# Diagonal blocks and query matrix copied by VectorE, decay's copy moved to ScalarE, program order of the engines changed

### What does this kernel compute?

```python
xn = layernorm(x)
q, k, v = (silu(short_conv(xn @ w, taps)) for each)     # 16 heads of 128, 512 tokens, batch 2
gk   = -exp(A_log) * softplus(xn @ f_w1 @ f_w2 + dt_bias)
beta = sigmoid(xn @ b_w);  q, k = l2norm(q) * 128**-0.5, l2norm(k)
for t in range(T):                                      # per head, S is 128 x 128
    S = S * exp(g_t)[..., None]
    err = v_t - k_t @ S
    S = S + b_t * outer(k_t, err)
    o_t = q_t @ S
o = rmsnorm(o) * o_norm_w * sigmoid(xn @ g_w1 @ g_w2 + g_b2)
y = x + o @ o_w + ffn(xn)      # ffn: Hadamard-rotated, silu(gate) * up, down
```

### Which lines change?

GpSimd had made each full matrix with one multiplication: the 32 columns read four times over, times a 0/1 mask of the quads. Now GpSimd zeroes the four buffers once at the start, and VectorE copies the four diagonal 32-row quads into them, for every pair, with four copies for r_t and four for aq. The copy of the decay's last block, one GpSimd operation per pair, becomes a ScalarE activation. At the same time the order of the steps is changed in the first steps, the body and the last steps of GpSimd, TensorE, ScalarE and VectorE: the body is also cut elsewhere, so that the third level's scores and the second level's products of a pair move from the start of one body to the end of the body before it. The sizes of the matmuls, the loads and the arithmetic of all other steps stay. The core of the diff (GpSimd, then TensorE's body, ScalarE, VectorE's new functions and the start of its body):

```diff
-            pool.memset(zeroed, 0.0).then_inc(sem["zeroed"], 1)
+            for blank in (zeroed, r_t[0][:, :], r_t[1][:, :], aq[0][:, :], aq[1][:, :]):
+                pool.memset(blank, 0.0).then_inc(sem["zeroed"], 1)
...
-                pool.tensor_copy(a_heads[:, :, SEQ:], a_heads[:, :, OWN:SEQ]).then_inc(sem["scaled"], 1)
...
-            def spread_queries(g):
-
-                pool.wait_ge(sem["aq_ready"], (LEVELS + 1) * g + SMALL + 1)
-                wait(pool, sem["o_ready"], g - 1)
-                pool.tensor_tensor(aq[g % 2][:, :].rearrange("p (e n i) -> p e n i", e=PAIR, n=NQ),
-                                   aq_q[:, :].rearrange("p (e i) -> p e i", e=PAIR).unsqueeze(2)
-                                   .broadcast_to([P, PAIR, NQ, Q]),
-                                   quad_mask.unsqueeze(1).unsqueeze(3).broadcast_to([P, PAIR, NQ, Q]),
-                                   ALU.mult).then_inc(sem["aq_spread"], 1)
-
-            def spread_blocks(g):
-
-                wait(pool, sem["u_ready"], NCH * (g - 1))
-                pool.wait_ge(sem["r_updated"], step(g, SMALL - 1))
-                pool.tensor_tensor(r_t[g % 2][:, :].rearrange("p (c n i) -> p c n i", c=BLK, n=NQ),
-                                   r_q[:, :].rearrange("p (c i) -> p c i", c=BLK).unsqueeze(2)
-                                   .broadcast_to([P, BLK, NQ, Q]),
-                                   quad_mask.unsqueeze(1).unsqueeze(3).broadcast_to([P, BLK, NQ, Q]),
-                                   ALU.mult).then_inc(sem["r_spread"], 1)
-
...
             def body(b, m, s, f):
-                if m is not None:
+                if f is not None:
+                    output_root(f)
+                if m is not None:
+                    scale(m, 2)
+                    scale(m, 3)
+                    scale(m, 4)
                     scale(m, 5)
                     root(m)
-                    spread_queries(m)
                     scale(m, 6)
-                    spread_blocks(m)
                     scale(m, 7)
                 if b is not None:
                     first_scales(b)
-                if s is not None:
-                    output_root(s)
-                if b is not None:
                     scale(b, 1)
-                    scale(b, 2)
-                    scale(b, 3)
-                    scale(b, 4)
 
...
                 if s is not None:
                     r_product(s, 3)
+                    turn_v(s, 0)
                     scores(s, 5)
-                    turn_v(s, 0)
-                    turn_v(s, 1)
                     x_product(s, 4)
                 if b is not None:
                     project_g(b, 0)
                 if s is not None:
                     r_product(s, 4)
                     scores(s, 6)
+                    turn_v(s, 1)
                     x_product(s, 5)
+                if b is not None:
+                    project_g(b, 1)
+                if s is not None:
                     r_product(s, 5)
                 if b is not None:
                     project_k(b, 0)
                 if s is not None:
                     turn_half(s)
+                    turn_keys(s)
                     x_half(s)
                     r_half(s)
-                    turn_keys(s)
+                if b is not None:
+                    project_k(b, 1)
+                if s is not None:
                     scan_u(s, 0)
+                if m is not None:
+                    pair_scores(m)
+                    scores(m, 1)
+                if s is not None:
+                    scan_out(s, 0)
+                if m is not None:
+                    spread_c(m)
+                if s is not None:
+                    scan_state(s, 1)
                 if f is not None:
                     turn_o(f)
-                if b is not None:
-                    project_g(b, 1)
-                if m is not None:
-                    pair_scores(m)
-                if s is not None:
-                    scan_out(s, 0)
-                if m is not None:
-                    spread_c(m)
-                if s is not None:
-                    scan_state(s, 1)
-                if m is not None:
-                    scores(m, 1)
-                if b is not None:
-                    project_k(b, 1)
                 if m is not None:
                     project_v(m, 0)
                 if s is not None:
                     scan_u(s, 1)
                 if m is not None:
                     scores(m, 2)
+                if s is not None:
+                    scan_out(s, 1)
+                if m is not None:
                     x_product(m, 1)
                 if s is not None:
-                    scan_out(s, 1)
+                    scan_state(s, 2)
                 if b is not None:
                     project_q(b)
                 if s is not None:
-                    scan_state(s, 2)
+                    scan_u(s, 2)
+                if m is not None:
+                    r_product(m, 1)
                 if f is not None:
                     out_product(f)
...
+                act.activation(by_head(a_s[:, :])[:, :, SEQ:], by_head(a_s[:, :])[:, :, OWN:SEQ], ACT.Copy)\
+                   .then_inc(sem["a_ready"], 1)
 
...
                 dve.tensor_tensor(r, r, update, ALU.subtract).then_inc(sem["r_updated"], 1)
 
+            def spread_blocks(g):
+
+                wait(dve, sem["u_ready"], NCH * (g - 1))
+                if g < 2:
+                    dve.wait_ge(sem["zeroed"], 5)
+                dve.wait_ge(sem["r_updated"], step(g, SMALL - 1))
+                for n in range(NQ):
+                    last = dve.tensor_copy(by_chunk(r_t[g % 2][:, :])[quad(n), :, quad(n)],
+                                           r_q[quad(n), :].rearrange("p (c i) -> p c i", c=BLK))
+                last.then_inc(sem["r_spread"], 1)
+
+            def spread_queries(g):
+
+                dve.wait_ge(sem["aq_ready"], (LEVELS + 1) * g + SMALL + 1)
+                wait(dve, sem["o_ready"], g - 1)
+                if g < 2:
+                    dve.wait_ge(sem["zeroed"], 5)
+                for n in range(NQ):
+                    last = dve.tensor_copy(by_chunk(aq[g % 2][:, :])[quad(n), :, quad(n)],
+                                           aq_q[quad(n), :].rearrange("p (e i) -> p e i", e=PAIR))
+                last.then_inc(sem["aq_spread"], 1)
...
             def body(b, m, s, f):
-                if m is not None:
-                    products(m)
-                if s is not None:
-                    conv_v(s, 3)
-                if m is not None:
-                    turn_sums(m)
-                if s is not None:
-                    level_masks(s, 4)
-                    update_r(s, 3)
+                if s is not None:
+                    spread_queries(s)
+                if f is not None:
+                    gate(f)
+                if s is not None:
                     turn_r(s, 4)
                     scaled_v(s, 0)
+                if m is not None:
+                    turn_sums(m)
+                if s is not None:
                     level_masks(s, 5)
-                if f is not None:
-                    query_factors(f)
-                    gate(f)
-                if m is not None:
-                    key_sums(m)
-                if s is not None:
+                    query_factors(s)
                     update_r(s, 4)
+                    spread_blocks(s)
                     turn_r(s, 5)
+                    scaled_v(s, 1)
                     level_masks(s, 6)
                 if f is not None:
                     norm_sums(f)
-                if s is not None:
-                    scaled_v(s, 1)
                 if m is not None:
                     diagonal(m)
+                    pair_products(m)
```

More of the change, by code:

```diff
@@ L91, in scaled_count @@
 def scaled_count(level):
-    return 3 + 3 * level
+    return 2 + 3 * level
 def program(nc, io, sb, ps, names):
@@ L403, in first_steps @@
                 scale(0, 1)
+                root(0)
                 scale(0, 2)
@@ L786, in first_steps @@
             def first_steps():
+                project_k(0, 0)
                 low_rank(1)
-                project_k(0, 0)
                 project_k(0, 1)
+                low_rank(0)
                 project_q(0)
-                low_rank(0)
+                project_g(0, 0)
                 beta_logits()
-                project_g(0, 0)
                 project_g(0, 1)
+                project_g(1, 0)
                 sums_of_products(0)
-                project_g(1, 0)
-                project_g(1, 1)
+                project_k(1, 0)
                 pair_scores(0)
                 scores(0, 1)
-                project_k(1, 0)
+                project_g(1, 1)
                 project_k(1, 1)
-                spread_c(0)
                 scores(0, 2)
                 project_v(0, 0)
+                project_v(0, 1)
+                scores(0, 3)
+                spread_c(0)
                 project_q(1)
```

(178 more changed lines are left out.)

69 lines of the change are left out of this document (27 added, 42 removed).

### What does the profiler show before the change?

The page is one execution under the profiler, slowest core; times in us unless marked ns, Lnnn a source line. Parts: engine busy times, 40 slices in busy tenths (PEclk is TensorE's granted clock), DMA queues, the critical chain, the costliest instruction groups (busy, mean ns, idle before and its releaser), DMA issues. The chain is left out here.

```text
span 417.4 us, 19436 instructions; the slowest of 8 cores (410.0 to 417.4 us)
## 1 busy us (share of the span) xinstructions
PE 357.4 (86%) x8504; PEld 260.6 (62%) x8504; DVE 247.5 (59%) x630; ACT 204.6 (49%) x398; POOL 254.6 (61%) x233
## 2 busy tenths in 40 slices
PE   1737779998889888989999998988998979879986
PEld 1422446766666656567657766676656767668874
DVE  3066487358945884685477646784167746374273
ACT  2293555456654665465545645555446532242421
POOL 3008538894889487955885578656685588774000
PEclk9997965999999999995999699978699586985999
DMA  7202020000090004000300030002000020000200
GB/s 212 90 0 104 3 67 5 2 4 4 5 312 22 4 5 131 2 5 4 131 2 4 5 127 6 3 5 68 2 2 4 5 68 2 28 5 4 101 2 13
DMA packets 5412, 16.32 MB, mean 39 GB/s; under 512 B 848, under 2 KB 1744, under 8 KB 4944
## 3 DMA queue, kind: packets, MB, share of 16 engines
q1 hardware_dynamic: 4464, 14.48, 10.5%
q10 hardware_dynamic: 864, 0.60, 0.6%
HBM read 14.94 MB, written 0.13 MB: 36 GB/s over the span
## 5 line engine op out<-in xcount | busy, mean ns | idle before, releaser
L369 POOL TENSOR_TENSOR kq<-kq,level_matrices 128x640 f32<-128x640 f32 x48 | 67.9, 1414 | 65.8 <-PE ps L516 63.3
L373 POOL TENSOR_TENSOR k<-k,level_matrices 128x512 f32<-128x512 f32 x48 | 59.1, 1230 | 0.0
L486 PE MATMUL ps<-xnT,wa 128*128 128x131 f32 (+1 forms) x128 | 42.7, 472 | 1.5 <-ACTq L979 1.5
L1312 DVE SCALAR_TENSOR_TENSOR v<-level_matrices,wb,v 128x511 f32<-128x511 f32 (+2 forms) x48 | 41.5, 917 | 1.2 <-ACT level_matrices L977 1.2
L1312 DVE SCALAR_TENSOR_TENSOR k<-level_matrices,wa,k 128x511 f32<-128x511 f32 (+2 forms) x48 | 36.7, 801 | 7.3 <-ACT level_matrices L977 5.9
L574 PEld LDWEIGHTS ps<-r_q,level_matrices 32*32 32x32 f32 x2048 | 24.6, 122 | 20.5 <-issue 12.4
L516 PEld LDWEIGHTS ps<-kq,k 128*32 128x32 f32 x2048 | 22.4, 117 | 17.5 <-issue 8.7
L349 POOL TENSOR_TENSOR kq<-k,a 128x1024 f32<-128x1024 f32 x8 | 19.0, 2370 | 23.3 <-ACT q L1012 23.3
L486 PE MATMUL ps<-xnT,wb 128*128 128x512 f32 x64 | 32.9, 639 | 0.0
L559 PE MATMUL ps<-t_q,level_matrices 32*32 32x16 f32 x2048 | 25.9, 187 | 8.0 <-DVE t_q L1405 7.9
L574 PE MATMUL ps<-r_q,level_matrices 32*32 32x16 f32 x2048 | 28.3, 192 | 4.8 <-ACT level_matrices L1096 2.6
(11 more groups left out here) (165 smaller groups left out, 847.5 us busy)
## 6 DMA issues: line engine op xcount, KB each, us to landing
wa<-in_rows_a SPq DMA_DIRECT2D x8, 652.0 KB, 6.2
wb<-in_rows_b SPq DMA_DIRECT2D x8, 392.0 KB, 3.1
wc<-in_o_w SPq DMA_DIRECT2D x8, 256.0 KB, 3.5
d<-in_w_gate SPq DMA_DIRECT2D x1, 1024.0 KB, 7.3
d<-in_w_up SPq DMA_DIRECT2D x1, 1024.0 KB, 10.0
level_matrices<-in_w_down SPq DMA_DIRECT2D x1, 1024.0 KB, 6.0
small<-in_small_w SPq DMA_DIRECT2D x1, 280.0 KB, 6.2
k_hat<-in_x SPq DMA_DIRECT2D x2, 128.0 KB, 3.3
```

What stands on the lines that cost most here:

```text
L369: pool.tensor_tensor(second, second, before[:, :, 0].unsqueeze(2).broadcast_to([P, n, run]), ALU.mult)\
L373: pool.tensor_tensor(first, first, keys_before.unsqueeze(3).broadcast_to([P, PAIR, SEQ >> l, run]), ALU.mult).then_inc(sem["scaled"], 1)
L486: last = pe.matmul(out, w[:, w_at:w_at + P], src[:, k, first:] if kts > 1 else src[:, :], start=(k == 0), stop=(k == kts - 1))
L1312: dve.scalar_tensor_tensor(y, x, taps[:, at:at + 1], y, ALU.mult, ALU.add)\
```

### How long did it take before?

| | us |
|---|---|
| median of 3 runs | 420.49 (419.66 to 426.0) |
| profiled execution | 419.23 |
| its span, slowest core (the others 410.0 to 416.4) | 417.4 |
| TensorE matmul busy | 357.4 (86%) |
| GpSimd busy | 254.6 (61%) |
| VectorE busy | 247.5 (59%) |
| ScalarE busy | 204.6 (49%) |

### What was expected?

The prediction took TensorE to bound the kernel, with VectorE's copies hidden. Half of 22.0 us of TensorE's waits, 11 us, off 420.5 gave about 410 us, with a range of 399 to 420.

### Did it help?

The kernel now needs 5.8% more time.

| | before | after |
|---|---|---|
| median, us | 423.25 (4 runs) | 443.94 (442.24 to 448.25, 4 runs) |
| ratio | 1 | 1.0584, 95% interval 1.0451 to 1.0716 |
| span, mean of the 8 cores | 412.6 | 434.4 |
| mean granted clock, mean of the 8 cores | 0.907 | 0.880 |
| TensorE idle by its waits, mean of the 8 cores | 60.1 | 69.0 |

The kernel is slower by 5.8%. The mean span grew by 21.8 us: 8.9 us are idle time of TensorE, and the other 13 are matmuls that took longer, at a lower granted clock.

The account below looks back on a forecast made before the run.

Parts of the forecast that it names:

- TensorE bounds the kernel, and its work stays the same: In the bodies: TensorE busy 45.07 of 50 us, its work unchanged, so only its idle time, some 4.9 us, can be won.
- GpSimd's relief comes through: On GpSimd: the blocks' spread, 1.89 us, and about 2 us of waiting go for each pair; the scaling comes earlier.
- VectorE's copies cost 2.5 us a pair and are hidden: Between update and transpose: eight copies, 20 us in all, hidden behind TensorE's scores and transposition of values.
- Half of 22 us of waits is won, 11 us: TensorE's waits: the new order wins half of 22.0 us, so 420.5 - 11 gives about 410 us.
- four waits: TensorE's waits for transposes 7.9, keys 5.7, the scan's right side 5.1 and the last small product 3.3 us.
- The clock doesn't move much: Clock at 0.83 in the 50 us stretch, expected not to move much; named the largest uncertainty.
- The strongest way to be slower, 434 us by GpSimd's root and the copies holding VectorE in each body: In seven bodies: the output norm's root, queued later, and block copies hold VectorE some 2 us each; slower had chance 0.10.

### Why was the prediction wrong?

The forecast was 410 us, faster by 10; the kernel took 443.9, a ratio of 1.058 (1.045 to 1.072).

**The main cause is the new program order, and in it one stretch of each body,** from the second to the fifth of the small products that build the inverse. With the two spreads put back on GpSimd and only the order new, the kernel took 446.4 us, 6.9% above before, so the loss doesn't need VectorE's copies. (The decay's copy on ScalarE, 0.42 us a pair, stayed in that kernel; it was not tried alone, and on the slowest core of the kernel after nothing waited for it.) That stretch went from 13.5 to 16.5 us (mean of 7 bodies on each of 8 cores; a body works up to four pairs of heads and takes 43.1 us before, 45.3 after), though a projection had left it, and TensorE's idle time in it from 1.5 to 3.8 us. Everywhere else in the body it fell, from 2.8 to 1.5. The bodies make 15.5 of the 21.8 us by which the mean span grew; another 5.6 lie ahead of the first scan, where the order of the first steps changed too and no run put it back.

- *TensorE bounds the kernel, and its work stays the same.* Right: 84% busy after, 86% before, with the same 8504 instructions.
- *GpSimd's relief comes through.* Right in itself: GpSimd is 23.6 us less busy, and the 5.7 us for which TensorE waited for scaled keys are gone.
- *VectorE's copies cost 2.5 us a pair and are hidden.* Right for the new order: 1.96 us a pair, hidden. But I costed them as if each engine ran alone. In the old order four copies of 0.78 us together take up to 2.7 when they meet GpSimd's scaling, and with the operations moved and no new order the kernel took 456.4 us. The new order keeps them apart (all 64 groups of aq's copies took 0.77 to 0.80 us): it makes the move free, no more.
- *Half of 22 us of waits is won, 11 us.* **This step failed.** I took four waits from the list of the kernel before, and let the new order halve them. The keys, the right side and the last small product did fall, from 14.1 to 2.0 us on the slowest cores, and the four together from 22.0 to 14.3, so 7.7 us were won there. But new idle time came elsewhere, which the sum put at nothing: I did not ask what the new order puts into the place of what it takes away. VectorE's program got the products and the third level's masks between the second level's update and the transpose behind it (244.78 to 246.80 us on core 2; the old program had nothing there), so the wait for the transposes rose from 7.9 to 12.3 us. Idle time without a releaser rose as well, from 6 to 18 us in the mean of the cores; 2.5 us of that stand ahead of the scan's first product, nearly all the rest inside runs of short matmuls. TensorE's whole idle time grew from 60.1 to 69.0 us instead of falling by 11.
- *The clock doesn't move much.* Wrong, and worth more than the idle time: the mean granted clock fell from 0.907 to 0.880, with 105 us a core at 1.2 GHz in place of 77, and the matmuls of the same sizes took 13 us longer (21.8 us of span less 8.9 of idle). The 28 us more at half the clock would cost 14 us, an estimate from these figures. Of the 54 falls of the clock behind the first steps, 46 begin in that one stretch; that its gaps cause them is argued from this place, not shown by a run.
- *The strongest way to be slower, 434 us by GpSimd's root and the copies holding VectorE in each body.* The side was right and the mechanism wrong, so that the time came within 10 us of it is luck. VectorE does wait for the root, 11.6 us in all, but mostly in the part of the body that got shorter (21.5 to 18.1 us, with some 2 us of work less), where TensorE's waits for VectorE halved (1.39 to 0.69 us a body). And with the copies back on GpSimd the kernel took as long (446.4 us).

No single wait carries the cost. With the third transpose moved ahead the kernel took 437.5 us, 4.6% above before instead of 5.8%. With the products ahead too it stayed at 437.2, as the wait moved to the values. With all four waits taken away and the spreads on GpSimd it took 440.9, and in the middle stretch idle time stood at 3.7 us a body, more than half of it without a releaser. Whatever was removed, this stretch kept 3.1 us of idle time or more, against 1.5 in the old order.

What the stalls without a releaser are, the traces show by their place. In all ten kernels measured, the old and the new order, TensorE has 1068 stalls of over 0.15 us without a releaser in the midst of one operation. Counted in TensorE's own instructions (matmuls, weight loads and the sequencer's, 17292 in all), every one of them stands at the same place of each 256, to within one instruction; of 4896 waits with a releaser 8 do. From one stall of core 2 to the next, at 199.03 and 204.22 us, TensorE ran 126 matmuls, as many weight loads and four more. And TensorE's program comes in 67 packets of 16 KiB on the instruction queue, one for some 256 instructions. The DMA view, core 2 of the kernel after, 199 to 207 us in 40 slices:

```profile
GB/s 0 0 0 0 0 0 0 0 0 0 0 82 0 0 0 0 0 0 0 0 0 0 0 0 0 0 0 0 0 0 0 0 0 82 0 0 0 0 0 0
```

The packet at 201.4 us is followed by the stall from 202.35 to 204.22. The 851 stalls of over 0.3 us from 62 us on ended 2.1 to 3.7 us after the start of the last packet, 2.5 in the median. So they are waits for the next block of the program: 109 of them, 14.5 us a core, in the kernel after, 58 and 5.6 us before. The Trainium skill, "Runtime: NRT & Kernel Launch", section "Instruction fetch mechanics", says that an engine's instructions come by DMA in blocks of 16 KiB, 256 instructions, and that the cost of crossing into the next is mostly hidden. The traces agree on the size, and differ on the hiding by these 14.5 us a core.

Open are three things. Why twice as many blocks come late in the new order: no run changed the supply, or moved the ends of the blocks alone, and putting longer work between the short matmuls cut the stalls in the stretch only from 2.18 to 1.70 us a body, and not the time (444.7 us). Why the low clock lasts longer after no more falls: it was not tried alone. And what the new first steps cost by themselves.

### What carries over to other kernels?

When a change moves work off an engine and reorders every program around it, cost the two apart: here each alone was slower (8.9% and 6.9%). A wait in the list is not time to be won until you know what VectorE or ScalarE runs in its place; read the one stretch in which several engines' short steps alternate, and count what each program puts between an update and the next step that needs it. Before work goes to VectorE as copies within SBUF, look at what GpSimd does at that moment. And where an engine stops in the midst of an operation with no releaser, count its instructions from one such stop to the next: here the count was a multiple of 256, to within one.

### What did the runs show of the hardware?

Four copies of 32x64 within SBUF took 0.78 us with GpSimd idle and up to 2.7 us beside its two scalings (1.27 and 1.05 us); four of 32x256 took 1.18 us, and up to 5.1 in the old order. TensorE stalls where a block of 256 of its instructions ends: all 1068 stalls of over 0.15 us in the midst of an operation, in ten kernels, stand there, up to 2.4 us long in the small products of the kernel after, and those of over 0.3 us end a median 2.5 us after a 16 KiB packet of the instruction queue. And a low clock followed gaps: after a stall of 1.88 us and a wait of 2.01 us, within 4 us of each other, the clock fell from 1.00 to a mean of 0.55 over the six microseconds from the second on.
